# Cross-attention: the keys split in two parts ahead of their spread over the heads, the spread on GpSimd, and the router's logits behind the second head group

**Profiler page.** One profiled execution on the slowest core, in us unless ns is written; L12 is line 12 of the kernel. 1 busy time (PEld: TensorE's weight loads), 2 busy tenths in 40 slices (PEclk: granted clock), 3 DMA queues, 4 the chain that ended last, 5 costly groups with the idle time before them and its releaser, 6 DMA issues.

```text
span 703.7 us, 12607 instructions
## 1 busy us (share of the span) xinstructions
PE 556.4 (79%) x2965; PEld 400.3 (57%) x2966; DVE 410.2 (58%) x855; ACT 272.6 (39%) x501; POOL 229.7 (33%) x335
## 2 busy tenths in 40 slices
PE   2678998889877687787767787549999999999940
PEld 2554565556444455566555565337777777678730
DVE  3456566675832478887678868826444454632326
ACT  3234434343423234443334421216445555743313
POOL 0004223331312122232113547703434544534322
PEclk9767899999955769897889889659999999999985
DMA  6011553255429187734200116577677778755666
GB/s 237 10 42 46 206 208 116 109 206 208 161 69 375 44 314 278 292 120 164 90 0 1 56 55 235 215 246 228 131 172 190 166 204 206 185 105 107 110 160 243
DMA packets 50520, 111.00 MB, mean 158 GB/s; under 512 B 7475, under 2 KB 9141, under 8 KB 48821
## 3 DMA queue, kind: packets, MB, share of 16 engines
q1 hardware_dynamic: 40724, 72.83, 29.1%
q0 software_dynamic: 9760, 37.75, 21.1%
HBM read 44.22 MB, written 66.08 MB: 157 GB/s over the span
## 4 chain that ended last, share of the span: by engine, by line
PE 56%; DVE 12%; issue 9%; DMA 7%; POOL 6%; ACT 5%; SPq 2%; ACTq 2%; DVEq 1%; POOLq 0%
PE pair L469 8%; PE pair L471 7%; PE pair L470 7%; POOL dispatched L1810 3%; PE qkv_ps L469 3%; PE pair L694 2%; PE out_a L469 2%; PE pair L874 2%; PE qkv_ps L470 2%; PE qkv_ps L471 2%; PE pair L507 2%; PE pair L545 2%; DMA qT<-maxT 2%; PE pair L519 2%; PE out_a L471 2%
## 5 line engine op out<-in xcount | busy, mean ns | idle before, releaser
L1856 POOL DMA_INDIRECT sums<-y_sb,slot_rows x38 | 61.8, 1625 | 66.4 <-ACT y_sb L1701 54.3
L469 PE MATMUL pair<-w_lo,xsT_hi 128*128 (+1 forms) x160 | 67.5, 422 | 4.8 <-DVE xsT_lo L1402 4.6
L1749 POOL TENSOR_SCALAR_AFFINE_SELECT probs<-probs 128x1024 f32<-128x1024 f32 x32 | 36.0, 1126 | 97.4 <-ACT probs L1501 97.4
L471 PE MATMUL pair<-w_hi,xsT_hi 128*128 (+1 forms) x160 | 63.7, 398 | 0.0
L1775 POOL TENSOR_TENSOR xprob<-xprob,xrec 128x512 f32<-128x512 f32 x32 | 33.4, 1047 | 91.8 <-DVE xrec L1121 91.7
L470 PE MATMUL pair<-w_hi,xsT_lo 128*128 (+1 forms) x160 | 63.3, 395 | 0.0
L986 DVE TENSOR_REDUCE neg_max<-pair 128x8 f32<-128x1024 f32 x32 | 39.1, 1222 | 31.8 <-PE pair L523 31.8
L1415 DVE TENSOR_TENSOR zT_lo<-pair,zT_hi 128x256 fp32r<-128x256 f32 x39 | 16.6, 425 | 58.6 <-ACT zT_hi L1694 58.6
L1339 DVE TENSOR_TENSOR w_lo<-w_raw,w_hi (+1 forms) x72 | 45.1, 685 | 8.2 <-ACT w_hi L1632 7.8
L1501 ACT ACTIVATE probs<-pair 128x1024 f32<-128x1024 f32 x32 | 32.9, 1029 | 33.2 <-PE pair L545 33.0
L1409 DVE TENSOR_TENSOR z<-silu_g,pair 128x256 f32<-128x256 f32 x39 | 16.4, 420 | 43.8 <-ACT silu_g L1688 43.7
(11 more groups left out here) (334 smaller groups left out, 1435.2 us busy)
## 6 DMA issues: line engine op xcount, KB each, us to landing
dispatched<-blank SPq DMA_DIRECT2D x145, 272.0 KB, 3.7
w_raw<-in_experts POOLq DMA_DIRECT2D x11, 1536.0 KB, 7.3
xs_in<-dispatched SPq DMA_DIRECT2D x41, 272.0 KB, 3.2
x<-sums SPq DMA_DIRECT2D x16, 256.0 KB, 5.2
sums<-blank SPq DMA_DIRECT2D x10, 256.0 KB, 3.4
xT<-in_xT SPq DMA_DIRECT2D x8, 256.0 KB, 2.7
x_in<-in_x SPq DMA_DIRECT2D x8, 256.0 KB, 3.0
ctxT<-in_ctxT SPq DMA_DIRECT2D x8, 256.0 KB, 3.0
```

Source lines behind the costliest of these rows:

```text
L469: pe.matmul(out, stat_hi, mov_lo, start=start, stop=False)
L471: return pe.matmul(out, stat_hi, mov_hi, start=False, stop=stop)
L1749: pool.affine_select(out=pr, in_=pr, pattern=[[0, 2 * REP], [1, 128]], compare_op=ALU.is_ge, fill=0.0, base=0, channel_multiplier=-1).then ...
L1856: pool.indirect_dma_start(acc_dram[q], bass.IndirectOffsetOnAxis(ap=slot_rows[q][:, 0:1], axis=0), y_sb[q][:], None, compute_op=ALU.add).t ...
```

**Starting point.**

| | before |
|---|---|
| median of 3 runs | 708.38 us |
| the profiled execution's own time | 705.34 us |
| its span in the profile | 703.7 us |
| busy: PE, DVE, ACT, POOL | 556.4, 410.2, 272.6, 229.7 us |
| cross-attention | about 242 to 419 us of the span |
| a step of it in the middle (x2s of one batch to that of the next) | 301.75 to 318.64 us, 16.9 us |
| busy in 304 to 321 us: PE, DVE, ACT, POOL | 14.20, 14.68, 7.69, 5.89 us |

**Task.**

```python
q = conv1x1(query, Wq, bq); k = conv1x1(key, Wk, bk); v = conv1x1(value, Wv, bv)
k = einsum('bdn,nk->bdk', k, proj_k)          # 128 tokens -> 32 keys
v = einsum('bdn,nk->bdk', v, proj_v)
# 16 heads of 8 channels, D = 128 channels, the 512 features are the queries
scores = einsum('bdhn,bdhk->bhnk', q, k) / 8 ** 0.5
prob = softmax(scores)
x = einsum('bhnk,bdhk->bdhn', prob, v)
out = conv1x1(x, Wm, bm)
...
scores = sigmoid(x @ gate_w.T) + bias         # the router, behind the next layer norm
topk_w, topk_idx = top_k(scores, 4)
```

**Change tried.** The 128x32 keys are first split, k_hi by ACT and k_lo by DVE. POOL then spreads both over the heads by the mask, between its second and third normalisation. On DVE the values come ahead of xq_low, and the 128x512 spread and subtraction of the keys go. On PE the logits go from ahead of the keys and values to behind the product of the second group with its values. POOL's loop takes two batches a turn, for the two buffers of keys.

```diff
--- before.py
+++ after.py
@@ -219,7 +219,7 @@
         def sb(name, shape, dt=F32):
             return cross_scope.enter_context(nc.sbuf_tensor(name, shape, dt))
 
-        keys = sb("keys", [128, XH, XK])
+        k_hi = sb("k_hi", [128, XK], F32R); k_lo = sb("k_lo", [128, XK], F32R)
         keys_hi = [sb(f"keys_hi{p}", [128, XH * XK], F32R) for p in (0, 1)]
         keys_lo = [sb(f"keys_lo{p}", [128, XH * XK], F32R) for p in (0, 1)]
         x1_hi = sb("x1_hi", [128, D], F32R); x1_lo = sb("x1_lo", [128, D], F32R)
@@ -272,7 +272,7 @@
         proj_summed = sem("proj_summed"); proj_sums = sem("proj_sums")
         ctxT_in = [sem(f"ctxT_in{p}") for p in (0, 1)]
         ctx_done = sem("ctx_done"); ctx_copied = sem("ctx_copied"); kv_done = sem("kv_done")
-        keys_ready = sem("keys_ready"); values_ready = sem("values_ready"); keys_hi_ready = sem("keys_hi_ready"); keys_lo_ready = sem("keys_lo_ready")
+        k_hi_ready = sem("k_hi_ready"); k_lo_ready = sem("k_lo_ready"); values_ready = sem("values_ready"); keys_hi_ready = sem("keys_hi_ready"); keys_lo_ready = sem("keys_lo_ready")
         x1_hi_ready = sem("x1_hi_ready"); x1_lo_ready = sem("x1_lo_ready"); xq_done = sem("xq_done")
         xq_hi_ready = sem("xq_hi_ready"); xq_lo_ready = sem("xq_lo_ready")
         xscore_done = sem("xscore_done"); xmax_ready = sem("xmax_ready"); xsub_done = sem("xsub_done"); xexp_done = sem("xexp_done")
@@ -677,6 +677,7 @@
 
                 if t == 0:
                     pe.wait_ge(xq_lo_ready, b + 1)
+                    pe.wait_ge(keys_hi_ready, b + 1)
                     pe.wait_ge(keys_lo_ready, b + 1)
                 if isinstance(b, int) and b == 0 and t < 2:
                     pe.wait_ge(y1_ready, B)
@@ -748,10 +749,6 @@
                 if b == HB + 1:
                     pe.wait_ge(sh_silu_done, FC)
                 cross_score(b, p, 3)
-                if 1 < b != HB + 1:
-                    if not final:
-                        pe.wait_ge(ctx_copied, 2 * b + 4)
-                    logits(b - 2)
                 if not final:
                     keys_values(b + 1)
                 if b == HB + 1:
@@ -763,6 +760,10 @@
                     cross_m(b - 1)
                 turn_xprob(b, 2)
                 cross_pv(b, p, 1)
+                if 1 < b != HB + 1:
+                    if not final:
+                        pe.wait_ge(values_ready, b + 2)
+                    logits(b - 2)
                 turn_xprob(b, 3)
                 cross_pv(b, p, 2)
                 if not final:
@@ -1077,23 +1078,19 @@
             dve.wait_ge(wo_done, B)
             dve.wait_ge(max_rows, 32 * B)
 
-            def head_keys(b, p):
-
-                dve.wait_ge(kv_done, b + 1)
+            def k_low(b):
+
+                dve.wait_ge(k_hi_ready, b + 1)
                 if not isinstance(b, int) or b > 0:
                     dve.wait_ge(keys_lo_ready, b)
-                    dve.wait_ge(keys_hi_ready, b)
-                k = k_ps.rearrange("c (o k) -> c o k", o=1).to_broadcast([128, XH, XK])
-                dve.tensor_tensor(keys[:], k, head_mask[:].rearrange("c (h o) -> c h o", o=1).to_broadcast([128, XH, XK]), ALU.mult).then_inc(keys_ready, 1)
+                dve.tensor_tensor(k_lo[:], k_ps, k_hi[:].bitcast(F32), ALU.subtract).then_inc(k_lo_ready, 1)
+
+            def head_values(b, p):
                 if not isinstance(b, int) or b > 1:
                     dve.wait_ge(xpv_done, 4 * b - 4)
                 v = v_ps.rearrange("k (j h d) -> k j h d", j=XH // HPT, h=HPT)
                 vm = value_mask[:].rearrange("k (a h d) -> k a h d", a=1, d=1).to_broadcast([128, XH // HPT, HPT, XD])
                 dve.tensor_tensor(values[p][:], v, vm, ALU.mult).then_inc(values_ready, 1)
-
-            def keys_low(b, p):
-                dve.wait_ge(keys_hi_ready, b + 1)
-                dve.tensor_tensor(keys_lo[p][:], keys[:].rearrange("c h k -> c (h k)"), keys_hi[p][:].bitcast(F32), ALU.subtract).then_inc(keys_lo_ready, 1)
 
             def x1_low(b):
                 dve.wait_ge(x1_hi_ready, b + 1)
@@ -1155,15 +1152,14 @@
                 xsum_rec(b, 1)
                 xmax_sub(b, 3)
                 if not final:
+                    k_low(b + 1)
+                    head_values(b + 1, 1 - p)
                     xq_low(b + 1)
                 xsum_rec(b, 2)
                 xsum_rec(b, 3)
-                if not final:
-                    head_keys(b + 1, 1 - p)
                 if not first:
                     residual2(b - 1)
                 if not final:
-                    keys_low(b + 1, 1 - p)
                     xmax_sub(b + 1, 0)
                 if not first:
                     x2_write(b - 1)
@@ -1175,8 +1171,8 @@
 
             dve.wait_ge(cross_in, 16 * 11)
             x1_low(0)
-            head_keys(0, 0)
-            keys_low(0, 0)
+            k_low(0)
+            head_values(0, 0)
             xq_low(0)
             xmax_sub(0, 0)
             xmax_sub(0, 1)
@@ -1570,11 +1566,11 @@
                     act.wait_ge(xscore_done, 4 * b)
                 act.activation(xq_hi[:], out_a[:], ACT.Identity, bias=bias_q[:, 0:1]).then_inc(xq_hi_ready, 1)
 
-            def keys_high(b, p):
-                act.wait_ge(keys_ready, b + 1)
-                if not isinstance(b, int) or b > 1:
-                    act.wait_ge(xscore_done, 4 * b - 4)
-                act.copy(keys_hi[p][:], keys[:].rearrange("c h k -> c (h k)")).then_inc(keys_hi_ready, 1)
+            def k_high(b):
+                act.wait_ge(kv_done, b + 1)
+                if not isinstance(b, int) or b > 0:
+                    act.wait_ge(keys_lo_ready, b)
+                act.copy(k_hi[:], k_ps).then_inc(k_hi_ready, 1)
 
             def xexp(b, t):
                 act.wait_ge(xsub_done, 4 * b + t + 1)
@@ -1607,11 +1603,10 @@
                 xexp(b, 2)
                 if not final:
                     xq_high(b + 1)
+                    k_high(b + 1)
                 xprobT_copy(b, 0)
                 xexp(b, 3)
                 xprobT_copy(b, 1)
-                if not final:
-                    keys_high(b + 1, 1 - p)
                 xprobT_copy(b, 2)
                 xprobT_copy(b, 3)
                 xo_high(b)
@@ -1623,7 +1618,7 @@
             act.wait_ge(x1_ready, B)
             act.wait_ge(wo_done, B)
             x1_high(0)
-            keys_high(0, 0)
+            k_high(0)
             xq_high(0)
 
             def split_high(buf, hi_sem, chunks=range(WCH)):
@@ -1784,10 +1779,24 @@
                 pool.wait_ge(x2s_ready, b + 1)
                 pool.tensor_copy(x2[:, bass.ds(b, 1), 0:D].rearrange("s o d -> s (o d)"), x2s[:]).then_inc(x2_ready, 1)
 
-            def cross_step(b):
-                first = isinstance(b, int) and b == 0
-                for t in range(4):
-                    xnormalise(b, t)
+            def head_keys(b, p):
+
+                for k, ready, dst, done in ((k_hi, k_hi_ready, keys_hi[p], keys_hi_ready), (k_lo, k_lo_ready, keys_lo[p], keys_lo_ready)):
+                    pool.wait_ge(ready, b + 1)
+                    if not isinstance(b, int) or b > 1:
+                        pool.wait_ge(xscore_done, 4 * b - 4)
+                    pool.tensor_tensor(dst[:].rearrange("c (h k) -> c h k", h=XH),
+                                       k[:].bitcast(F32).rearrange("c (o k) -> c o k", o=1).to_broadcast([128, XH, XK]),
+                                       head_mask[:].rearrange("c (h o) -> c h o", o=1).to_broadcast([128, XH, XK]), ALU.mult).then_inc(done, 1)
+
+            def cross_step(b, p):
+                first, final = isinstance(b, int) and b == 0, isinstance(b, int) and b == B - 1
+                xnormalise(b, 0)
+                xnormalise(b, 1)
+                if not final:
+                    head_keys(b + 1, 1 - p)
+                xnormalise(b, 2)
+                xnormalise(b, 3)
                 if not first:
                     rstd_2(b - 1)
                     x2_keep(b - 1)
@@ -1809,15 +1818,17 @@
                     pool.wait_ge(x2_ready, b + 1)
                 pool.indirect_dma_start(xs_dram, bass.IndirectOffsetOnAxis(ap=row_of[:, j, b:b + 1], axis=0), x2[:, b], None).then_inc(scattered, 16)
 
-            cross_step(0)
+            head_keys(0, 0)
+            cross_step(0, 0)
             pool.wait_ge(w_in, 16)
             load_weights(T["experts"][0], 0)
-            with pool.Fori(1, HB + 1) as b:
-                cross_step(b)
+            with pool.Fori(0, HB // 2) as i:
+                cross_step(i * 2 + 1, 1)
+                cross_step(i * 2 + 2, 0)
             pool.wait_ge(w_in, 32)
             load_weights(T["experts"][1], 1)
             for b in range(HB + 1, B):
-                cross_step(b)
+                cross_step(b, b % 2)
                 if b == B - 1:
                     rstd_2(B - 1)
                     x2_keep(B - 1)
```

**Forecast.** No engine is full: each cross-attention step is a loop through PE, DVE, ACT and POOL. Middle, logit-free, first and last step terms sum to +1 to +2 us, giving 709.5 us, between 704.5 and 713.5.

**Effect.** Run time went up by 0.79%.

| | before | after |
|---|---|---|
| median of 20 runs each | 704.6 us | 711.24 us |
| the profiled execution's own span | 703.7 us | 710.1 us |
| first xmax to the last step's fourth xmax | 156.12 us | 156.52 us |
| x2s of batch 6 to the second row_of | 23.56 us | 29.57 us |
| second row_of to the end | 268.2 us | 268.7 us |

The ratio is 1.0079 with an interval of 1.0048 to 1.0111: the kernel became slower by about 5.5 us. The ratio leaves out the slow runs among the 20 of each kernel, and so it differs from that of the two medians, 1.0094 or 6.6 us. Single executions of one kernel spread over 13 to 15 us (698.49 to 711.43 us before, 703.80 to 718.72 us after), so stretches of the two traces are compared, and not spans alone.

What follows compares the result with a forecast made beforehand.

Steps and rivals of the forecast that it cites:

- The keys wait in the middle steps goes, and the moved logits fill it, +0.3 us a step: Four middle steps with logits: PE's wait for DVE's keys_lo goes, moved logits take its place; scores at 316.5 against 316.25 us.
- POOL has room for two spreads: Two spreads of about 1.05 us before POOL's third normalisation, ending it about 313.2 instead of 312.68 us, at little cost.
- About 0.2 us less for a step without logits: Two cross-attention steps without logits: each gets about 0.2 us shorter.
- +0.3 us for the first step: First cross-attention step: DVE waits for the split keys, adding 0.3 us.
- About +0.8 us in the last, where the logits delay the output straight away: Last cross-attention step: the moved logits delay the output directly, adding about 0.8 us.
- Each of seven steps gains 0.6 us by the missing wait: Strongest opposing case: PE turns its third group early, pieces overlap, giving 704 us; faster by over 0.5% had chance 0.18.

**Why the time lies in the forecast's range, and which step of the forecast failed.**

The main cause of the measured outcome: the kernel is slower by 5.5 us (ratio 1.0079) because in the last of the eight cross-attention steps the router's logits now run between TensorE's third and fourth turn of the probabilities. This delays the output by 0.9 us, and TensorE, which had just come to 2.4 GHz, falls back to 1.2 GHz for some 12 us of dense work on the path, which costs 5.1 us more (from xo_lo of batch 7, the low part of its cross-attention output, to the second row_of, the routing of the second half: 22.30 us before, 27.37 us after). With the logits of that one step put back, and everything else of the change kept, the stretch from batch 6's x2s, the output of its second norm, to that routing took 23.25 us instead of 29.57, and the ratio was 0.9995; with the logits of that step computed at both places the ratio was 1.0064. The 5.1 us are read from one trace of each kernel: in all of those where the clock fell at this place the stretch from xo_lo to the routing took 27.4 to 27.5 us, and in four where it held, 22.3 to 23.0 us.

- **"The keys wait in the middle steps goes, and the moved logits fill it, +0.3 us a step": right for the step that it was worked out for, not for each.** In that step the next scores start 14.57 us behind the x2s write after the change, 14.50 us before it, though PE had 2.4 GHz throughout after and 1.2 GHz for 3.4 us of it before. With the new keys and all logits at their old place, the step took 16.26 us against 16.90 before, at the same mean clock: the wait was worth 0.6 us, and the logits took it back. In the steps of batches 2 and 4 the new keys gained 0.5 and 0.8 us at like clocks and the moved logits took nothing back. From the first xmax (a row maximum of the scores) to the last step's fourth the change cost 0.4 us, where the terms of the first seven steps add up to 1.1 us; steps of single traces differ by 2 us and more with the clock, so this bears out the size of the sum and no single term.
- **"POOL has room for two spreads": right.** They took 1.05 us each and ended 0.04 us ahead of the third normalisation. The split of the 128x32 keys took 0.18 us on DVE, estimated at 0.2.
- **"About 0.2 us less for a step without logits": right in direction for one of the two.** The second step went from 14.82 to 14.29 us, both at 2.4 GHz. The other went from 37.60 to 38.19 us, at a mean clock of 0.86 and 0.82.
- **"+0.3 us for the first step": too small in the trace.** It went from 16.76 to 18.70 us. DVE waited 1.08 us for the rounded keys as forecast, but PE also ran at 1.2 GHz in more of that step (mean clock 0.60 against 0.66). Of the six kernels with the new keys five took 18.7 to 19.8 us for it, and the one with the last logits behind x2's turn 14.59 us, at a clock of 0.89; the two with the old keys took 16.76 and 18.09 us. The clock moves this step by more than the term, so its price stays open.
- **"About +0.8 us in the last step, where the logits delay the output straight away": the step that failed.** The direct delay was sized well, 0.9 us (0.94 us from batch 6's x2s to batch 7's xo_lo). The term held nothing for the clock, though the stretch behind it is dense TensorE work on the path, where 1.2 instead of 2.4 GHz costs 5.1 us. With it the sum of +1 to +2 us would have been +6 to +7. The likeliest case named, a change within 0.5% at a chance of 0.64, did not come; slower by over 0.5% had 0.18.
- **"709.5 us, between 704.5 and 713.5": the time, 711.24 us, lies in the range by luck.** The forecast stood on a median of three runs, 708.38 us, and over 20 runs the kernel before took 704.6 us. As a difference the forecast was +1.1 us, between -3.9 and +5.1; measured were 5.5 us by the ratio and 6.6 us by the medians. A starting point 3.8 us too high made up for most of the missing term.
- **"Each of seven steps gains 0.6 us by the missing wait", the way to the other side:** three middle steps gained 0.5 to 0.8 us by the new keys, with all logits at their old place. The kernel as a whole gained nothing clear of noise by them, with a ratio of 0.9975 (0.9937 to 1.0013), where 704 us would have been 0.994. With the logits of the last step behind x2's turn, and those of the middle steps moved, the ratio was 0.9963 (0.9927 to 0.9999).

What the fall hangs on was narrowed down and not settled. With the logits computed at both places, TensorE's idle stretch early in the step was as short as before (2.79 us) and the clock fell all the same, so the missing early work isn't it. With the logits behind x2's turn the same work didn't bring it. Nor does the moment of the rise divide the kernels: where the clock fell again it had risen 1.5 to 2.3 us ahead of batch 6's x2s, and where it held 1.2 to 1.9 us ahead, save in the kernel with these logits in the tail, where it rose 0.2 us behind x2s. What stays is their place between the two turns: either that the fourth turn and all behind it come 1.3 us later, or what mix of work fills the time up to the next waits. No run tells these apart. With the logits alone moved and the keys made as before, the stretch lost 6.6 us in the trace but the kernel only 2.1 us (ratio 1.0030). In its trace the time up to the first xmax, which the edit doesn't touch, was 3.9 us shorter; why the kernel lost so little over all its twelve runs is open.

The Trainium skill, in "TensorE: Matmul & The Clock Gate", Part 1 on the clock gate, says that the low clock is the default and that activity lifts it. The two levels are seen here: 512-column matmuls start 0.43 us apart at the one and 0.24 us at the other. The same page of the Trainium skill puts the fall behind idleness, a long stretch of it or, in its section "A second HAM failure mode", many short pauses between groups of matmuls. The fall at 402.7 us in the changed kernel, within PE's idle stretch of 4.01 us, agrees with it. By the busy time of the profile the trace doesn't bear either out for the fall at 413 us: in the changed kernel PE had run since 404.76 us with one pause of 0.32 us when the clock fell at about 413 us, and in the kernel before, with the more pauses in that stretch, it stayed. Here the measurement decides: an engine that counts as busy is no sign that its clock stays.

**What to carry to other kernels.**

A piece of work moved through all turns of a loop has to be costed in the last turn by itself: there the next turn's work is missing that would hide it, and what follows is on the path. Where dense matmuls follow on the path, ask what the move does to TensorE's clock right ahead of them, and read the granted clock of that stretch in both traces: here it made 5.1 of 6.0 us. A wait removed in a middle step is worth nothing where the work moved in the same change takes its place; try the two parts alone. And a step of one trace is compared with that of another only beside the granted clock of both: here it moved one and the same step by up to 4 us.

**What the runs showed of the hardware.**

TensorE's clock can fall in the midst of work. In three kernels with the last logits between the third and fourth turn it rose and fell again at once (at about 409.6 and 413.0 us after the change), with one pause of 0.32 us of PE up to the turn of batch 6's x2; between lay products, the twelve logits' matmuls 0.11 us apart, and turns. It then stayed at 1.2 GHz for over 12 us of dense matmuls. In the kernel before, in those with the last logits early, and in the one with them behind x2's turn, PE paused twice up to that turn (0.32 and 0.45 us before the change) and the clock stayed at 2.4 GHz. POOL's product of two 128x512 operands took 1.05 us whether it wrote float32 in place or the spread keys as float32r, and DVE's spread of the keys took 0.63 us.
